# Audio tower on one core: GpSimd rebuilds kept rows and adds in pairs, and the next batch's front is moved inside the four groups of the first multi-head stage

## The chip, the core and the metric

One core of one Trainium2 chip. The metric is the device time of one execution in microseconds. The kernel before: 1732.98 us, median of 3 runs (1730.9 to 1740.69).

## The reference, cut to what matters

Five parts run one after the other on 4 batches of 750 rows with 256 features: an average over time with a product (token embedding), one-head attention, a block of 16-head causal attention beside a routed mixture of experts, windowed 16-head attention, and a quantised feed-forward. The change is in the third:

```
u = layernorm(h)                                   # 4 x 750 x 256
q, k, v = u @ wq, u @ wk, u @ wv                   # 16 heads of 16
attn = softmax(where(causal, q k^T / 4, min))      # in each head
x1 = u + rmsnorm((attn v) @ wo, attn_norm_w)       # dense path, goes on to w1, w3, w2
probs = softmax(u @ router_w); top 2 of 8          # sparse path, rows of u to the experts
h = h + x1 + rmsnorm(ffn(x1), ...) + rmsnorm(experts(u), ...)
```

So the rows `u` of a batch are needed twice: at the front of its attention, and again after its output product, when `x1 = u + ...` is built.

## The kernel before

The stage is `stage_heads` with `local=False` (tiles named `b_...`); the same function with `local=True` (tiles `d_...`) makes the windowed stage. It runs over 4 batches; each has 6 tiles of 125 rows and 4 groups of 4 heads. `PLACES["b"]` and the code that follows it write every step down with a time in units of groups, `Order` (class at the top) sorts the steps of all batches by time, and each engine walks the same sorted list (`Order.run`) and issues its own part of each step. A batch is 4 units long. So the times fix the order on every engine, and semaphores do the rest. `later_...` of an engine shifts a kind of step on that engine alone.

What a batch does, by step name:
- **norm** (L1358): VectorE takes mean and variance of 6 tiles (`bn_stats`, `bn_aggr`), GpSimd raises to the power -0.5 (L1285), VectorE waits for it and writes `u` (L1369).
- **uT**, **qk**, **cut** (L1036, L140 to L142, L1402, L1214, L1301): the rows are turned on TensorE, multiplied with the weights of q and k, and cut in three bf16 parts by ScalarE, VectorE and GpSimd. SyncE writes the parts to DRAM (L991), waits, and loads groups 0 and 1 of the next batch from there as stacked operands (L975); groups 2 and 3 are loaded when the batch before has done with them.
- **router**, **route**, **place**: logits of 8 experts by 36 small products, the two best on VectorE (18 steps), slot numbers, then 12 indirect DMAs by GpSimd that scatter the rows of `u` (L1326).
- **first** (22 units in a group): scores of a group whose maxima VectorE reduces (L1508); **maxima**, **turn**, **max_in** bring them into the operand. These run one group ahead of:
- **second**, **weigh**, **weighed**: scores again with the maximum taken off (L1117), the exponential on ScalarE (L1260), the product with v (L1140), a copy (L1539).
- rows out, during the next batch's group 0: **back**, **oT**, **wo** (L1586), then **rms** (ScalarE squares, GpSimd power, L1337) and **hd**: three VectorE instructions a tile (L1595 multiplies, L1598 adds the kept rows, L1600 adds to `h`), then **hdT** turns the tile (L1175, L1604).
- **keep** (L1356): as the next front overwrites `u` before rows out are done, VectorE copies `u` to `u_kept` just ahead of norm.

TensorE's units outside of second and weigh share 4 PSUM banks in turn: a unit waits until the one four places before it was emptied (`side` in `pe_steps`). Per batch, the front stands in group 1 and 2 of the batch before:

```
steps_of_batch += [(KEEP_AT - GROUPS + 0.001, ("keep", ()))]
steps_of_batch += [(FRONT_AT - GROUPS, ("norm", ()))]
for n in range(2):
    t0 = FRONT_AT + at_["qk"] - GROUPS + at_["qk_each"] * n
    steps_of_batch += over(t0, t0 + at_["qk_by"], [("qk", (n, ec, s)) for s in range(2) for ec in range(KC)])
    steps_of_batch += [(t0 + at_["cut"], ("cut", (n,)))]
```

Batch 0's front (keep to the second cut) is issued from the stage before it, at the places `NEXT_AT`.

Of the kernel before, what the change touches and what calls it, by code (L numbers as in the profile page):

```python
# [6 lines left out]
F32 = mybir.dt.float32  # L7
# [137 lines left out]
def stage_tok_attn(nc, keep, sems, io, h, ident, identb, ready, scratch, cleared, place, end, early):  # L145

    with ExitStack() as stack:
# [329 lines left out]
        def _(dve):  # L477
# [25 lines left out]
            def step(kind, b, args, n_unit):  # L503
# [96 lines left out]
NEXT_AT = (0.04, 0.05, 0.35, 0.45, 0.9, 1.2, 1.3, 1.45, 1.6, 1.9, 2.0, 2.1, 2.25, 2.4, 2.8)  # L600
NEXT_CUTS = (9, 14)
# [3 lines left out]
EARLY_ROOM = 24608  # L605
# [4 lines left out]
    "b": dict(ahead=0.219, firsts=0.60, turn=0.783, max_in=0.943, front=1.487, keep=1.469, rows_out=0.992, normed=1.337,  # L610
              uT0=0.14, uT1=0.30, qk=0.36, qk_each=0.35, qk_by=0.30, cut=0.33, router=1.1, place=1.3,
              later_pe={}, later_act={}, later_dve={}, later_pool={}),
# [13 lines left out]
def stage_heads(nc, keep, m, low, front, io, h, ident, identb, local, routing, scratch, used, q=None, staging=None,  # L626
# [13 lines left out]
    mv = m.sb(f"{L}_mv", [TT, NT, 2], F32)  # L640
    rstd = m.sb(f"{L}_rstd", [TT, NT], F32)
# [33 lines left out]
    else:  # L675
# [16 lines left out]
        r_prob = low.sb("b_r_prob", [TT, NT, E_N], F32)  # L692
# [102 lines left out]
    if not local:  # L795
        steps_of_batch += [(GROUPS + ROWS_OUT_BY, ("rms", ()))]
        steps_of_batch += over(GROUPS + ROWS_OUT_BY, GROUPS + NORMED_BY,
                               [(name, (i - lag,)) for i in range(NT + 1) for name, lag in (("hd", 0), ("hdT", 1))
                                if 0 <= i - lag < NT])
        steps_of_batch += [(KEEP_AT - GROUPS + 0.001, ("keep", ()))]  # L800
# [23 lines left out]
    if local:  # L824
# [6 lines left out]
    c = m.counts(stats=NT, mv=NT, ve=1, rstd=1, u=NT, uT_hi=len(UT), uT_lo=len(UT), rope_mul=16, rope_sum=4,  # L831
# [5 lines left out]
                 rden=NT, o=NT, oT=NT, h=NT, r_max=1, r_sub=1, r_exp=1, r_sum=1, r_inv=1, r_prob=1, top_v=NT,  # L837
                 top_i=NT, route=1, hd_raw=NT, ss=NT, rms_ve=1, rms=1, hd_t=NT,
                 f_row=3 * NT, f_mv=NT + 1, f_pow=1, hd=NT, hdT_hi=NT, hdT_lo=NT, top_f=1, member=2, member_b=1, placing=9, slots=1, hdT_out0=64, hdT_out1=64, hdT_out2=64)
# [175 lines left out]
    def pe_steps(pe):  # L1015
# [11 lines left out]
        def step(kind, b, args, n_unit):  # L1027
# [142 lines left out]
            elif kind == "hdT":  # L1170
                (i,) = args
                pe.wait_ge(c["hd"].sem, at("hd", b, i + 1))
# [108 lines left out]
    def pool_steps(pool):  # L1281
        def step(kind, b, args, n_unit):
            if kind == "norm":
                pool.wait_ge(c["ve"].sem, at("ve", b))
                pool.tensor_tensor(rstd[:], rstd[:], half[:], ALU.pow).then_inc(c["rstd"].sem, 1)  # L1285
# [43 lines left out]
            elif kind == "table" and b == B - 1:  # L1329
                pool.wait_ge(tabled, 1)  # L1330
                for e in range(E_N):
                    pool.indirect_dma_start(scratch["slots"],
                                            bass.IndirectOffsetOnAxis(ap=pad[:, e:e + 1], axis=0),
                                            zero_rows[:], None).then_inc(sent, 16)
            elif kind == "rms":
                pool.wait_ge(c["rms_ve"].sem, at("rms_ve", b))
                pool.tensor_tensor(rms[:], rms[:], half[:], ALU.pow).then_inc(c["rms"].sem, 1)  # L1337
# [3 lines left out]
    def dve_steps(dve):  # L1341
# [8 lines left out]
        def step(kind, b, args, n_unit):  # L1350
# [3 lines left out]
            if kind == "keep":  # L1354
                if b > 0:
                    dve.tensor_copy(u_kept[:], u[:])  # L1356
# [1284 lines left out]
```

## Time and profile before

| what | value |
|---|---|
| median of 3 runs | 1732.98 us |
| the profiled execution | 1733.0 us |
| its span on the core | 1731.2 us |
| mean granted clock of TensorE | 0.895 |
| busy TensorE, VectorE, ScalarE, GpSimd | 83%, 64%, 41%, 16% |
| main part of the stage (first second to the last group's copy) | 312 to 810 us |
| batch 2's period, from copy to copy of group 3 | 426.3 to 561.8 us |

A granted clock of 1.00 is 2.4 GHz and 0.50 is 1.2 GHz. Groups are told by the ends of `b_pv_sb` copies (L1539): of batch 1's four groups they are 460.0, 500.7, 541.3 and 561.8 us. Stretches are in us from the start of the span.

### The profile page before, as it was taken

How to read it: one execution, taken by the hardware profiler on the slowest of the kernel's cores; microseconds unless marked ns; L12 is line 12 of the kernel's file. 1: busy time of each engine (PE TensorE's matmuls, PEld its weight loads, DVE VectorE, ACT ScalarE, POOL GpSimd, SP SyncE). 2: the span in 40 equal slices, each digit the busy share in tenths (PEclk: the TensorE clock that was granted, in tenths of full speed). 3: DMA queues.
4: the chain of work that ended last, by engine and by line, in shares of the span. 5: the costliest groups of instructions: out<-in, count | busy, mean ns of one | idle time of the engine just before them, and what ended most of it. 6: DMA issues, size and time to landing. Idle time of an engine off the chain costs nothing. (4 is left out here: it accounts for less than half of the span.)

```text
span 1731.2 us, 27957 instructions
## 1 busy us (share of the span) xinstructions
PE 1429.5 (83%) x10126; PEld 1092.2 (63%) x10126; DVE 1108.5 (64%) x2472; ACT 704.6 (41%) x1437; POOL 280.8 (16%) x213
## 2 busy tenths in 40 slices
PE   4577877988988988888598999978777988999676
PEld 3467775665565655654486888867664666667436
DVE  5576655766776775682564443567566686867596
ACT  1123140544543544355353554434324433434385
POOL 1111123013013014100000001744102230200000
PEclk8689887989898988889799999988888999999988
DMA  4000026035026026130712333323056342340002
GB/s 136 1 1 1 1 83 156 15 108 144 24 92 169 18 78 171 52 95 17 228 51 71 102 104 98 99 66 122 21 119 210 92 147 70 108 106 6 4 1 72
DMA packets 102584, 141.04 MB, mean 81 GB/s; under 512 B 30467, under 2 KB 91372, under 8 KB 102444
## 3 DMA queue, kind: packets, MB, share of 16 engines
q1 hardware_dynamic: 85644, 120.67, 23.6%
q0 software_dynamic: 12672, 13.45, 2.9%
q10 hardware_dynamic: 4134, 5.13, 1.0%
q8 instruction: 84, 1.38, 0.3%
q14 instruction: 50, 0.41, 0.1%
HBM read 77.27 MB, written 61.27 MB: 80 GB/s over the span
## 5 line engine op out<-in xcount | busy, mean ns | idle before, releaser
L1260 ACT ACTIVATE b_probs<-b_ps 125x500 f32<-125x500 f32 (+1 forms) x352 | 188.2, 569 | 137.3 <-PE b_ps L1121 128.3
L1508 DVE TENSOR_REDUCE b_neg<-b_ps 125x1 f32<-125x500 f32 (+3 forms) x304 | 183.1, 643 | 62.8 <-PE b_ps L1086 59.9
L1081 PE MATMUL b_ps<-b_k_st,b_q_st 96*125 96x500 bf16 (+3 forms) x512 | 142.7, 344 | 23.5 <-DMA b_k_st<-scratch_stacks 15.2
L1260 ACT ACTIVATE d_probs<-d_ps 125x504 f32<-125x504 f32 (+1 forms) x176 | 100.3, 589 | 147.1 <-PE d_ps L1121 129.6
L1117 PE MATMUL b_ps<-b_q_st,b_k_st 99*125 99x500 bf16 (+3 forms) x512 | 142.8, 341 | 9.6 <-ACT b_probs L1260 9.3
L1508 DVE TENSOR_REDUCE d_neg<-d_ps 125x2 f32<-125x504 f32 (+2 forms) x176 | 115.1, 674 | 45.7 <-PE d_ps L1086 45.1
L1081 PEld LDWEIGHTS b_ps<-b_k_st,b_q_st 96*125 96x125 bf16 x512 | 66.6, 153 | 62.9 <-DVE b_neg L1508 16.0
L1140 PE MATMUL b_ps<-b_probs,b_v_ext 125*32 125x238 f32 (+6 forms) x1408 | 102.5, 407 | 0.2
L1117 PEld LDWEIGHTS b_ps<-b_q_st,b_k_st 99*125 99x125 bf16 x512 | 66.0, 148 | 53.1 <-ACT b_probs L1260 35.4
L140 PE MATMUL c_ps<-c_hd,c_dw_hi 128*128 128x500 f32 x192 | 78.6, 410 | 21.1 <-DMA c_hd<-scratch_hdT 10.9
L1081 PE MATMUL d_ps<-d_k_st,d_q_st 96*125 96x252 bf16 (+2 forms) x384 | 75.1, 287 | 21.6 <-DMA d_k_st<-scratch_stacks 15.2
L1117 PE MATMUL d_ps<-d_q_st,d_k_st 99*125 99x252 bf16 (+2 forms) x384 | 72.4, 278 | 23.9 <-ACT d_probs L1260 16.5
L2135 POOL DMA_INDIRECT c_rows<-scratch_slot_out,slot x48 | 62.2, 1297 | 169.8 <-DMA scratch_slot_out<-c_obufs 149.6
L140 PE MATMUL c_ps<-c_ew_hi,c_g_hi 128*128 x216 | 78.6, 364 | 5.3 <-DVE h L2151 3.6
L1081 PEld LDWEIGHTS d_ps<-d_k_st,d_q_st 96*125 96x125 bf16 x384 | 48.4, 147 | 47.2 <-issue 25.4
L141 PE MATMUL c_ps<-c_hd,c_dw_hi 128*128 128x500 f32 x192 | 77.3, 403 | 0.0
L142 PE MATMUL c_ps<-c_hd,c_dw_lo 128*128 128x500 f32 x192 | 77.1, 402 | 0.0
L1117 PEld LDWEIGHTS d_ps<-d_q_st,d_k_st 99*125 99x125 bf16 x384 | 47.6, 142 | 46.4 <-ACT d_probs L1260 24.5
L1121 PE MATMUL b_ps<-b_mask_k,identb 125*125 125x125 bf16 (+2 forms) x304 | 75.3, 248 | 0.0
L141 PE MATMUL c_ps<-c_ew_lo,c_g_hi 128*128 x216 | 73.5, 340 | 0.0
L142 PE MATMUL c_ps<-c_ew_hi,c_g_lo 128*128 x216 | 73.5, 340 | 0.0
L1086 PE MATMUL d_ps<-d_mask_q,identb 125*125 125x504 bf16 (+1 forms) x176 | 71.0, 403 | 0.0
(381 smaller groups left out, 3828.9 us busy)
## 6 DMA issues: line engine op xcount, KB each, us to landing
scratch_stacks<-b_part SPq DMA_DIRECT2D x48, 375.0 KB, 4.3
scratch_stacks<-d_part SPq DMA_DIRECT2D x48, 375.0 KB, 3.9
b_q_st<-scratch_stacks SPq DMA_DIRECT2D x16, 562.5 KB, 5.1
b_k_st<-scratch_stacks SPq DMA_DIRECT2D x16, 562.5 KB, 7.2
d_q_st<-scratch_stacks SPq DMA_DIRECT2D x16, 562.5 KB, 4.8
d_k_st<-scratch_stacks SPq DMA_DIRECT2D x16, 562.5 KB, 6.4
c_xrows<-scratch_slots SPq DMA_DIRECT2D x54, 128.0 KB, 2.1
c_ew_raw<-in_L_ffn_ew_dram SPq DMA_DIRECT2D x24, 256.0 KB, 5.3
```

What stands on the lines that cost most here:

```text
L140: eng.matmul(out, lhs[0], rhs[0], start=first, stop=False)
L141: eng.matmul(out, lhs[0], rhs[1], start=False, stop=False)
L142: return eng.matmul(out, lhs[1], rhs[0], start=False, stop=last)
L1081: mm = pe.matmul(out[:, k], q_st[0:STACK, hh, i * TT:(i + 1) * TT], k_st[0:STACK, hh, k0:k0 + n], start=k == 0, stop=True, skip_group_chec ...
L1086: mm = pe.matmul(out[:, :, n - w:n], identb[:TT, :TT], mask.unsqueeze(1).to_broadcast([TT, per, w]), start=False, stop=True, skip_group_ch ...
L1117: mm = pe.matmul(out[:, e], k_st[0:ROWS, hh, j * TT:(j + 1) * TT], q_st[0:ROWS, hh, q0:q0 + n], start=e == 0, stop=True, skip_group_check= ...
L1121: mm = pe.matmul(out[:, :, 0:w], identb[:TT, :TT], mask_k[:, 0:w].unsqueeze(1).to_broadcast([TT, nh, w]), start=False, stop=True, skip_gro ...
L1140: mm = pe.matmul(ps[32 * e:32 * e + 32, 4 + bank, a0 - s0:a1 - s0], v_ext[:, j, g * HG + e, :], probs[:, (g * NT + j) % 2, e, a0 - q0:a1 - ...
L1260: act.activation(dst, second_out(x, unit), ACT.Exp).then_inc(c["exp"].sem, 1)
L1508: dve.tensor_reduce(dst, ps[:TT, bank, 0:per * n].rearrange("p (m n) -> p m n", n=n), AX_X, ALU.max, negate=True).then_inc(c["maxed"].sem, 1)
L2135: pool.indirect_dma_start(rows[k][:, ring(i)], None, scratch["slot_out"], bass.IndirectOffsetOnAxis(ap=slot[:, k, i:i + 1], axis=0))\
```

## The change

In the first multi-head stage:
- `keep` is no VectorE copy of `u` but a GpSimd step of 6 instructions that compute `u_kept` anew from `h`, mean and `rstd` of the batch, at 1.600 of its own groups. For that `mv` and `rstd` have two buffers, and norm waits for `kept` of two batches before.
- `hd`: still 6 multiplications on VectorE; the addition of the kept rows is made for two tiles at a time (512 elements a partition), and the addition to `h` by GpSimd, for two tiles at a time too. `hdT` comes two steps behind `hd`, not one. `back` of tile 0 waits for the additions to `h` of the batch before.
- The times: norm at 0.931 (on VectorE 0.886) of the batch before in place of 1.487, and with it uT (1.07 to 1.12, was 1.63 to 1.79), qk (1.25 to 1.41 and 1.59 to 1.76, was 1.85 to 2.15 and 2.20 to 2.50), cut (1.58 and 1.92, was 2.18 and 2.53), router (2.0, was 2.59), place (2.35, was 2.79). Firsts are a little closer together, turn and max_in a little later.
- `r_prob` shares memory with `r_sub`; the front that is issued from the stage before has one step less.

```diff
@@ -599,4 +599,4 @@
 
-NEXT_AT = (0.04, 0.05, 0.35, 0.45, 0.9, 1.2, 1.3, 1.45, 1.6, 1.9, 2.0, 2.1, 2.25, 2.4, 2.8)
-NEXT_CUTS = (9, 14)
+NEXT_AT = (0.05, 0.35, 0.45, 0.9, 1.2, 1.3, 1.45, 1.6, 1.9, 2.0, 2.1, 2.25, 2.4, 2.8)
+NEXT_CUTS = (8, 13)
 NEXT_UNITS = 11
@@ -604,3 +604,3 @@
 FRONT_ROOM = 2 * 6016 + 3 * 6016 + 6016
-EARLY_ROOM = 24608
+EARLY_ROOM = 24800
 N_RAW = 3 * KC * D
@@ -609,5 +609,6 @@
 PLACES = {
-    "b": dict(ahead=0.219, firsts=0.60, turn=0.783, max_in=0.943, front=1.487, keep=1.469, rows_out=0.992, normed=1.337,
-              uT0=0.14, uT1=0.30, qk=0.36, qk_each=0.35, qk_by=0.30, cut=0.33, router=1.1, place=1.3,
-              later_pe={}, later_act={}, later_dve={}, later_pool={}),
+    "b": dict(ahead=0.219, firsts=0.557, turn=0.839, max_in=0.964, front=0.931, keep=1.600, rows_out=0.992,
+              normed=1.337, uT0=0.140, uT1=0.187, qk=0.314, qk_each=0.349, qk_by=0.164, cut=0.330, router=1.064,
+              place=1.419, later_pe={}, later_act={"rms": -0.008},
+              later_dve={"norm": -0.045, "turn": 0.065, "route": 0.021}, later_pool={}),
     "d": dict(ahead=0.383, firsts=0.673, turn=1.0, max_in=1.148, front=0.0, keep=-0.051, rows_out=1.42, normed=0.026,
@@ -639,4 +640,4 @@
     stats = m.sb(f"{L}_stats", [TT, NT, 6], F32)
-    mv = m.sb(f"{L}_mv", [TT, NT, 2], F32)
-    rstd = m.sb(f"{L}_rstd", [TT, NT], F32)
+    mv_of = m.sb(f"{L}_mv", [TT, 2, NT, 2], F32)
+    rstd_of = m.sb(f"{L}_rstd", [TT, 2, NT], F32)
     if local:
@@ -691,3 +692,3 @@
         r_exp = low.sb("b_r_exp", [TT, NT, E_N], F32)
-        r_prob = low.sb("b_r_prob", [TT, NT, E_N], F32)
+        r_prob = r_sub
         top_v = low.sb("b_top_v", [TT, NT, E_N], F32)
@@ -797,5 +798,5 @@
         steps_of_batch += over(GROUPS + ROWS_OUT_BY, GROUPS + NORMED_BY,
-                               [(name, (i - lag,)) for i in range(NT + 1) for name, lag in (("hd", 0), ("hdT", 1))
+                               [(name, (i - lag,)) for i in range(NT + 2) for name, lag in (("hd", 0), ("hdT", 2))
                                 if 0 <= i - lag < NT])
-        steps_of_batch += [(KEEP_AT - GROUPS + 0.001, ("keep", ()))]
+        steps_of_batch += [(KEEP_AT, ("keep", ()))]
     steps_of_batch += over(GROUPS, GROUPS + ROWS_OUT_BY, rows_out)
@@ -830,3 +831,3 @@
     LOADS = 2
-    c = m.counts(stats=NT, mv=NT, ve=1, rstd=1, u=NT, uT_hi=len(UT), uT_lo=len(UT), rope_mul=16, rope_sum=4,
+    c = m.counts(stats=NT, mv=NT, ve=1, rstd=1, kept=NT, u=NT, uT_hi=len(UT), uT_lo=len(UT), rope_mul=16, rope_sum=4,
                  part0=2 * SPLITS, rest=2 * SPLITS, part1=2, part2=2, parts_out=16 * 2 * len(SLOTS),
@@ -836,5 +837,5 @@
                  neg_in=48 * GROUPS, sec_mm=GROUPS * N_SEC, exp=GROUPS * N_SEC, pv_mm=GROUPS * NT, pv_sb=GROUPS,
-                 rden=NT, o=NT, oT=NT, h=NT, r_max=1, r_sub=1, r_exp=1, r_sum=1, r_inv=1, r_prob=1, top_v=NT,
+                 rden=NT, o=NT, oT=NT, h=NT if local else NT // 2, r_max=1, r_sub=1, r_exp=1, r_sum=1, r_inv=1, r_prob=1, top_v=NT,
                  top_i=NT, route=1, hd_raw=NT, ss=NT, rms_ve=1, rms=1, hd_t=NT,
-                 f_row=3 * NT, f_mv=NT + 1, f_pow=1, hd=NT, hdT_hi=NT, hdT_lo=NT, top_f=1, member=2, member_b=1, placing=9, slots=1, hdT_out0=64, hdT_out1=64, hdT_out2=64)
+                 f_row=3 * NT, f_mv=NT + 1, f_pow=1, hd=NT // 2, hdT_hi=NT, hdT_lo=NT, top_f=1, member=2, member_b=1, placing=9, slots=1, hdT_out0=64, hdT_out1=64, hdT_out2=64)
 
@@ -1171,3 +1172,3 @@
                 (i,) = args
-                pe.wait_ge(c["hd"].sem, at("hd", b, i + 1))
+                pe.wait_ge(c["hd"].sem, at("hd", b, i // 2 + 1))
                 bank = side(n_unit)
@@ -1283,4 +1284,12 @@
             if kind == "norm":
+                rstd = rstd_of[:, b % 2]
                 pool.wait_ge(c["ve"].sem, at("ve", b))
-                pool.tensor_tensor(rstd[:], rstd[:], half[:], ALU.pow).then_inc(c["rstd"].sem, 1)
+                pool.tensor_tensor(rstd, rstd, half[:], ALU.pow).then_inc(c["rstd"].sem, 1)
+            elif kind == "keep" and b < B - 1:
+                pool.wait_ge(c["hd"].sem, at("hd", b, 0))
+                if b == 0:
+                    pool.wait_ge(c["rstd"].sem, at("rstd", 0))
+                for i in range(NT):
+                    pool.tensor_scalar(u_kept[:, i], h[:, tile_no(b, i), :], mv_of[:, b % 2, i, 0:1],
+                                       rstd_of[:, b % 2, i:i + 1], ALU.subtract, ALU.mult).then_inc(c["kept"].sem, 1)
             elif kind == "cut":
@@ -1334,2 +1343,7 @@
                                             zero_rows[:], None).then_inc(sent, 16)
+            elif kind == "hd" and args[0] % 2:
+                (i,) = args
+                pair, rows = slice(i - 1, i + 1), slice(tile_no(b, i - 1), tile_no(b, i) + 1)
+                pool.wait_ge(c["hd"].sem, at("hd", b, i // 2 + 1))
+                pool.tensor_tensor(h[:, rows, :], hd[:, pair], h[:, rows, :], ALU.add).then_inc(c["h"].sem, 1)
             elif kind == "rms":
@@ -1353,6 +1367,6 @@
                 dve.wait_ge(c["unit_mm"].sem, unit_done(n_unit))
-            if kind == "keep":
-                if b > 0:
-                    dve.tensor_copy(u_kept[:], u[:])
-            elif kind == "norm":
+            if kind == "norm":
+                mv, rstd = mv_of[:, b % 2], rstd_of[:, b % 2]
+                if not local and b >= 2:
+                    dve.wait_ge(c["kept"].sem, at("kept", b - 2))
                 for i in range(NT):
@@ -1363,3 +1377,3 @@
                 dve.wait_ge(c["mv"].sem, at("mv", b))
-                dve.tensor_scalar(rstd[:], mv[:, :, 1], LN_EPS, None, ALU.add).then_inc(c["ve"].sem, 1)
+                dve.tensor_scalar(rstd, mv[:, :, 1], LN_EPS, None, ALU.add).then_inc(c["ve"].sem, 1)
                 dve.wait_ge(c["rstd"].sem, at("rstd", b))
@@ -1541,2 +1555,4 @@
                 (i,) = args
+                if i == 0 and b > 0 and not local:
+                    dve.wait_ge(c["h"].sem, at("h", b, 0))
                 rows = ps[:TT, bank, :].rearrange("p (h w) -> p h w", w=2 * HD)
@@ -1591,11 +1607,12 @@
                 (i,) = args
-                tile = tile_no(b, i)
                 if i == 0:
                     dve.wait_ge(c["rms"].sem, at("rms", b))
+                    if b < B - 1:
+                        dve.wait_ge(c["kept"].sem, at("kept", b))
                 dve.scalar_tensor_tensor(hd[:, i], hd[:, i], rms[:, i:i + 1], norm_w[:], ALU.mult, ALU.mult)\
                    .then_inc(c["hd_t"].sem, 1)
-                dve.wait_ge(c["hd_t"].sem, at("hd_t", b, i + 1))
-                dve.tensor_tensor(hd[:, i], hd[:, i], rows_of(b)[:, i], ALU.add).then_inc(c["hd"].sem, 1)
-                dve.wait_ge(c["hd"].sem, at("hd", b, i + 1))
-                dve.tensor_tensor(h[:, tile, :], hd[:, i], h[:, tile, :], ALU.add).then_inc(c["h"].sem, 1)
+                if i % 2:
+                    dve.wait_ge(c["hd_t"].sem, at("hd_t", b, i + 1))
+                    pair = slice(i - 1, i + 1)
+                    dve.tensor_tensor(hd[:, pair], hd[:, pair], rows_of(b)[:, pair], ALU.add).then_inc(c["hd"].sem, 1)
             elif kind == "hdT":
```

## Rows read from the trace of the kernel before

**Rows 1.** The page of the whole run: busy time of each engine.
```profile
PE 1429.5 (83%) x10126; PEld 1092.2 (63%) x10126; DVE 1108.5 (64%) x2472; ACT 704.6 (41%) x1437; POOL 280.8 (16%) x213
```
**Rows 2.** Stretches: us, busy PE, PEld, DVE, ACT, POOL, clock, DMA share, GB/s.
```profile
426.00:460.00 34.00, 33.49 (x287) 24.18 (x285) 22.16 (x50) 19.58 (x49) 0.70 (x1) 1.00 0.07 17
460.00:501.00 41.00, 31.61 (x232) 20.69 (x233) 33.43 (x81) 16.65 (x34) 1.98 (x2) 0.83 0.13 39
501.00:541.00 40.00, 34.53 (x262) 24.22 (x261) 23.34 (x74) 16.48 (x31) 14.92 (x11) 0.79 0.70 205
```
**Rows 3.** Waits of TensorE from 312 to 810 us: us in total, times, longest.
```profile
PE b_ps L1081 <- DMA b_k_st<-scratch_stacks: 15.2, 3, 5.8
PE b_ps L1036 <- DVE b_u L1369: 12.9, 3, 4.4
```
**Rows 4.** Finer stretches from 455 to 537 us, columns as in rows 2.
```profile
455.00:460.70 5.70, 4.84 (x47) 2.83 (x45) 3.67 (x9) 4.70 (x16) 1.36 (x1) 1.00 0.00 0
460.70:479.80 19.10, 15.25 (x83) 9.22 (x87) 18.52 (x44) 8.95 (x18) 0.00 (x0) 0.73 0.25 75
479.80:486.80 7.00, 2.62 (x29) 1.94 (x22) 5.50 (x21) 1.14 (x4) 1.32 (x1) 0.94 0.06 20
520.10:537.20 17.10, 11.87 (x74) 7.77 (x74) 7.05 (x41) 3.07 (x7) 6.75 (x7) 0.50 0.83 220
527.00:532.00 5.00, 0.34 (x2) 0.21 (x2) 2.14 (x12) 0.22 (x1) 1.67 (x3) 0.50 1.03 264
```
**Rows 5.** TensorE in order of time: start, us, engine, line.
```profile
458.52 0.37 PE L1081 MATMUL b_ps<-b_k_st,b_q_st 96*125 96x500 bf16 x1
...
462.86 0.63 PE L1081 MATMUL b_ps<-b_k_st,b_q_st 96*125 96x500 bf16 x1
```
**Rows 6.** ScalarE's last cut of batch 2's front, in order of time.
```profile
516.33 1.47 ACT L1214 ACTIVATE b_part<-b_rest 128x1500 bf16<-128x1500 f32 x1
```
**Rows 7.** Groups of GpSimd by line, whole run: count, busy us, mean ns, idle before.
```profile
L1301 POOL TENSOR_TENSOR b_part<-b_rest,b_part 128x1500 bf16<-128x1500 f32 x8 | 24.3, 3040 | 116.1 <-ACT b_part L1214 116.1
...
L1316 POOL TENSOR_SCALAR q_wq<-q_raw 128x1024 bf16<-128x1024 f32 x4 | 11.1, 2780 | 28.1 <-ACT q_raw L1236 28.1
```
**Rows 8.** Groups of VectorE by line and shape, 426 to 562 us.
```profile
L1600 DVE TENSOR_TENSOR h<-b_o,h 125x256 f32<-125x256 f32 x6 | 2.5, 425 | 0.2
L1598 DVE TENSOR_TENSOR b_o<-b_o,b_u_kept 125x256 f32<-125x256 f32 x6 | 2.5, 424 | 0.2
...
L1402 DVE TENSOR_TENSOR b_rest<-b_ps,b_part 128x376 f32<-128x376 f32 x4 | 2.2, 550 | 3.6 <-POOL b_part L1301 2.0 <-ACT b_part L1198 1.0 <-issue 0.4
...
L1359 DVE BATCH_NORM_STATS2 b_stats<-h 125x6 f32<-125x256 f32 x6 | 2.1, 411 | 0.0
L1369 DVE TENSOR_SCALAR b_u<-h,b_mv,b_rstd 125x256 f32<-125x256 f32 x6 | 2.0, 408 | 1.4 <-POOL b_rstd L1285 1.4
L1375 DVE TENSOR_TENSOR b_uT_lo<-b_ps,b_uT_hi 128x500 fp32r<-128x500 f32 x3 | 2.0, 671 | 3.4 <-ACT b_uT_hi L1188 3.4
...
L1356 DVE COPY b_u_kept<-b_u 125x1536 f32<-125x1536 f32 x1 | 1.0, 955 | 0.0
...
L1362 DVE BATCH_NORM_AGGREGATE b_mv<-b_stats 125x2 f32<-125x6 f32 x6 | 0.5, 156 | 0.0
```
**Rows 9.** VectorE's addition of 512 elements a partition: ns least, median, most.
```profile
L956 DVE TENSOR_TENSOR d_w_lo<-d_prod,d_w_hi x3: 682/683/683, 1100.1 to 1101.3; 128x512 fp32r<-128x512 f32 x3
```
**Rows 10.** TensorE's weight loads of the q and k products, whole run.
```profile
L140 PEld LDWEIGHTS b_ps<-b_uT_hi,b_w_hi 128*128 128x128 f32 x64 | 12.5, 196 | 7.3 <-issue 6.7
```
**Rows 11.** TensorE before it waits for norm, first and last of its runs.
```profile
477.17 0.37 PE L1117 MATMUL b_ps<-b_q_st,b_k_st 99*125 99x500 bf16 x1
...
480.94 0.32 PE L1117 MATMUL b_ps<-b_q_st,b_k_st 99*125 99x375 bf16 x1
```
**Rows 12.** VectorE beside GpSimd, 1187 to 1192 us, in order of time.
```profile
1188.23 3.69 DVE L2210 SCALAR_TENSOR_TENSOR c_rows<-c_rows,c_rms_m,c_moe_w 125x256 f32<-125x256 f32 x2 [0.23 <-POOL c_rms_m L2118]
...
1188.18 3.05 POOL L1306 TENSOR_TENSOR d_part<-d_rest,d_part 128x1500 bf16<-128x1500 f32 x1
```

## The prediction

> **What bounds the kernel.** I read the page first: TensorE is busy 83% of the span, VectorE 64%, GpSimd 16% [rows 1]. The change touches the first multi-head stage alone, so its stretches come next [rows 2]: a batch takes 34, 41, 40 and 20.5 us for its groups 0 to 3. In group 0 TensorE is busy 33.5 of 34 us at the full clock, and nothing is to be gained there. In groups 1 and 2, which hold the rows out of the batch before and the front of the batch after, it is busy 31.6 of 41 and 34.5 of 40 us, at a clock of 0.83 and 0.79. The waits of TensorE [rows 3] name the holes: for the stacked operands of the next batch (15.2 us in 3 waits) and for `u` (12.9 in 3), one of each in every batch but the last.
>
> The finer stretches [rows 4] say who is late. From 460.7 to 479.8 VectorE is busy 18.5 of 19.1 us and TensorE 15.3: VectorE is the bound, and the clock is 0.73. From 479.8 to 486.8 VectorE makes norm and TensorE stands (2.6 of 7.0). From 520.1 to 537.2 the clock is 0.50 throughout, and from 527 to 532 TensorE has 0.3 us of work and then waits for the load. So there are three places: VectorE's stretch, norm, and the load. Half a clock is dear: the same 500-column product takes 0.37 us at the full clock and 0.63 at half [rows 5], so 1 - 0.37/0.63 = 41% of TensorE's busy time in a half-clock stretch would go with the clock back.
>
> **The load.** The chain to it: ScalarE's cut begins at 516.3 [rows 6], and TensorE moves again at 532.0 when the k operand has landed [rows 4]: 15.7 us, with GpSimd's 3.0 us for the third part [rows 7], the writes and the load. It starts at 2.53 of the groups and is wanted at 2.79. After the change it starts at 1.92, 0.87 of a group ahead; a group 2 will take over 30 us, so 26 us are there for 15.7. In GpSimd's queue the second cut then has behind 1.58 the first cut (3.0 us) and keep (4.2 at most, below) ahead of it: 7.2 us, against (1.92 - 1.58) x 40 = 13.6. In SyncE's queue the load of group 1 waits for the seconds of group 1, which end at about 1.88, so it holds up nothing. The wait goes: -4.5 us a batch (of 5.0; the rest is work and the reply to place). Nothing is late next: the unit behind it waits for its bank alone.
>
> **The clock behind it.** TensorE is busy 11.9 us at half clock from 520.1 to 537.2 [rows 4]; 41% is 4.9 us. The clock falls right behind the router's 36 products of 8 columns, and those stay, so I let a third be lost still: -3 us a batch. Bounds 0 and -4.9.
>
> **VectorE's stretch and norm.** Its solid work from 460.7 to 486.8 lasts 26.1 us. Out of it go the 6 additions to `h` (6 x 0.425 = 2.55), the copy of `u` (0.95) [rows 8], the difference of 6 x 0.424 and 3 pair additions of 0.68 (0.5) [rows 8, 9], and norm as a block, which goes ahead of it to 0.886: 2.1 + 0.5 + 1.4 idle + 2.0 and the epsilon step, 6.2 us [rows 8]. In come 3 uT subtractions (3 x 0.67 = 2.0) and the first four of qk (4 x 0.55 = 2.2) [rows 8]. Left: 26.1 - 10.2 + 4.2 = 20.1 us.
>
> Norm now begins at about 455 of this trace, among the last firsts of group 0. VectorE has 12 us idle in that group (22.2 of 34 busy [rows 2]), but norm is one block, and TensorE can run only four banks ahead: wo and first units, with a second and a weigh between, some 3 us; then it stands about 3 us. VectorE then owes what it did from 455 to 460.7, 3.7 us [rows 4], and after it the 20.1. With 0.5 of port wait (below) it is through at 455 + 6.2 + 3.7 + 20.1 + 0.5 = 485.5, where it now is at 486.8 without uT and qk. By then TensorE has turned the rows and made half of qk: 12 turns and 24 products at the pace of their weight loads of 0.196 us [rows 10], an estimate of 2.4 + 4.7 = 7.1 us. It owes the seconds, the weigh and the turn that now stand from 477.2 to 481.3, 4.1 us [rows 11]. Together 7.1 - 4.1 + 1.3 = 4.3 us ahead. I take **-3 us** a batch, as an engine without a gap on one side always makes some on the other. Bounds: -4.3, and +2 (first rival).
>
> **GpSimd.** An addition of 2 x 256 elements: at 3040/1500 = 2.0 ns an element 1.0 us, at the scalar form's 2780/1024 = 2.7 ns 1.4 us; I take 1.0, as the first row is the same operation. Keep: 6 x 256 elements, 4.2 us at 2.7 ns, 3.1 at 2.0 [rows 7]. Neither is on the path: `u_kept` is wanted 3.4 groups later, `back`, which waits for the additions to `h`, 2.7 groups later. But one thing is. Beside a GpSimd addition of 3.05 us two VectorE instructions with two SBUF inputs each took 3.69 us together, so the first of them lasted until GpSimd was done [rows 12]. hd's multiplication has two such inputs. Of the three pairs of a batch only the first is followed closely by one, behind a reduction of 0.6 us: 0.4 to 0.5 us, between 0 and 3 x 1.4 = 4.2. Keep stands beside reductions and subtractions from PSUM: 0.
>
> The Trainium skill (SBUF — State Buffer, "Who interferes with whom") calls the ports that the two engines share an exclusive lock, held for the whole instruction, against a VectorE instruction with two SBUF inputs while GpSimd reads. By this rule every such meeting costs the rest of the addition, which makes the third rival's time if all meet; the trace agrees (3.69 us for two).
>
> **Sum.** Steady batches (1 and 2): -4.5 - 3 - 3, say -10 each. Batch 0 has no rows out, so VectorE is no bound in it; it has a load wait of 5.8 us [rows 3] and 2 of clock: -8. Batch 3 has no front; its rows out shed 3.05 us of VectorE and pay 0.5: -2. In the tail behind group 3, where hd stands alone, a shorter VectorE chain (1.7 us a pair for 2.6) is eaten by a port wait of up to 1.0 a pair: 0, between -1.5 and +1.5. GpSimd's last addition is hidden by the last hdT. In all -30 from the profiled execution's 1733.0 us, which is the median (1732.98): **1703 us**, and 1691 to 1716 for this case alone. What a measurement of this kernel cannot tell from no change is 0.5%, 8.7 us.
>
> **Rivals.** (1) *Given back, no change.* VectorE's solid stretch grows by waits inside it: now it waits 3.4 us a batch for ScalarE ahead of uT and 1.8 (half of 3.6) ahead of rest [rows 8]. Where these fall into the stretch in which it is the bound, -3 becomes -3 + 5.2, some +2, and with more gaps the clock gives nothing: a steady batch gains 2.5, batch 0 some 2: 1733 - 7 = 1726. For it: exponentials stand ahead of those ScalarE copies. Against: reductions now lie between. Chance 0.17. (2) *Slower.* TensorE is four banks ahead when norm begins in group 0 and stands for the whole 6.2 us, and the clock falls there and stays at half through VectorE's stretch. That costs 3 more for the stand, 5.2 of waits, and 41% of some 15 busy us that now run at the full clock, 6: 14 against the 10.5 won, +3.5 in each of three batches: 1743. It decides from where the stand in group 0 passes 5 us and group 1 takes over 50. Against: in group 0 VectorE waits for TensorE, so TensorE is not ahead. Chance 0.13. (3) *Ports.* Every pair meets a multiplication at GpSimd's slower rate: 4.2 - 0.5 = 3.7 us in each of 3 to 4 batches, 1703 + 12 = 1715. Chance 0.07. (4) *The load wait stays*, as keep delays the cuts: -3 a steady batch and less elsewhere, 1733 - 11 = 1722. Chance 0.05. The forecast has 0.58.
>
> Faster than 1724.3: 0.58 + 0.07 + 0.04 = 0.69. Within: 0.17. Slower than 1741.6: the rest, 0.14, for (2) and what may go wrong beside it. From 1690 to 1737 the range leaves out nearly all of (2) and a twentieth at the fast end.
>
> **What would show it.** No wait at L1081 for `b_k_st`; the loads of groups 0 and 1 issued 15 us or more before the first unit; the clock back at 1.00 soon behind the router; a wait of about 3 us at a wo or first unit of group 0 in place of 4.3 at the turn of `u`; no copy; GpSimd additions of 1.0 to 1.4 us, and one multiplication a batch that is longer than 0.48; a batch's period of about 126 us in place of 135.5. I am wrong if group 1 grows by as much as group 2 shrinks, so that the period stays at 135, or if GpSimd's additions sit between VectorE's instructions in every pair.

## The result, and the profile after

The changed kernel takes 1705.1 us in the median of 4 runs (1703.1 to 1707.1), against 1731.9 us for the kernel before (1728.0 to 1740.7) measured beside it. The ratio is 0.9849, with a 95% interval of 0.9821 to 0.9877: 1.5% faster. The forecast was 1703. The profiled execution has a span of 1702.9 us (before 1731.2), and TensorE's mean granted clock in it is 0.908 (before 0.895).

The page's first part answers to [rows 1]. TensorE has 14 us less of busy time for the same 10126 products, so this much came back through the clock (13.1 of it in this stage). VectorE has 39 instructions fewer, and GpSimd 30 more and 37 us more of work:
```profile
PE 1415.5 (83%) x10126; PEld 1080.7 (63%) x10126; DVE 1097.5 (64%) x2433; ACT 705.8 (41%) x1437; POOL 317.9 (19%) x243
```
The same batch by groups answers to [rows 2] (columns: stretch, its length, busy us and instructions of PE, PEld, DVE, ACT and POOL, clock, DMA share, GB/s):
```profile
420.40:460.90 40.50, 35.13 (x282) 25.15 (x281) 26.55 (x69) 18.79 (x47) 2.69 (x2) 0.92 0.05 12
460.90:499.60 38.70, 33.63 (x274) 23.53 (x272) 28.16 (x57) 21.52 (x41) 15.81 (x11) 1.00 0.43 139
499.60:527.00 27.40, 25.76 (x227) 16.19 (x227) 20.75 (x70) 12.75 (x25) 8.87 (x9) 0.94 0.60 156
527.00:547.50 20.50, 20.09 (x196) 12.32 (x196) 15.81 (x31) 10.63 (x21) 7.03 (x6) 1.00 0.43 118
```
Group 2 gave up 13 us (40.6 to 27.4), group 1 two, group 3 nothing, and group 0 took 6.7 back (33.8 to 40.5): the front of the next batch now begins in it. In all this batch went from 135.5 to 127.1 us at a clock of 0.96 for 0.89; first the line before, then the one after:
```profile
426.30:561.80 135.50, 119.37 (x972) 81.42 (x972) 94.59 (x232) 63.45 (x133) 23.28 (x17) 0.89 0.32 93
420.40:547.50 127.10, 114.61 (x973) 77.18 (x972) 91.27 (x222) 63.69 (x133) 34.40 (x26) 0.96 0.35 99
```
TensorE's busy time shrank by 4.8 us and its idle time by 3.6. All four batches, from the copy that ends one to the copy that ends the next (the first from its first second on), took 114.0, 135.5, 136.7 and 111.4 us before, and take 108.7, 127.1, 127.8 and 106.4: 5.3, 8.4, 8.9 and 5.0 less, 27.6 of the span's 28.3. The stage ahead of them is 0.6 shorter, and the tail behind the last group, where TensorE now waits 5.4 us for the first pair instead of 4.7 for the first tile, 0.6 longer.

The largest waits of TensorE from 305 to 782 us answer to [rows 3] (total, times, longest):
```profile
PE b_ps L1082 <- DVE b_neg L1522: 11.5, 9, 5.2
PE b_ps L1168 <- DVE b_neg L1522: 9.7, 2, 4.9
PE b_ps L1118 <- ACT b_probs L1261: 7.1, 19, 0.5
PE b_ps L1160 <- DVE b_neg_b L1522: 6.3, 1, 6.3
```
The loads (15.2 us) and `u` (12.9) are both gone. In their place stands, within the first two lines, one wait of about 5 us in each of batches 0 to 2, for a bank that VectorE's maximum at L1522 has yet to empty: at a first unit (L1082) in batch 0, at wo (L1168) in batches 1 and 2. The 6.3 us at L1160 stands in batch 3, where VectorE makes the slot tables. Before, 6.0 us stood behind the same step, at a first unit.

The stretches between the groups show where it stands (answers to [rows 4]):
```profile
454.40:461.30 6.90, 5.80 (x25) 3.62 (x26) 5.28 (x13) 1.95 (x6) 1.33 (x1) 0.51 0.00 0
461.30:482.00 20.70, 16.36 (x110) 11.33 (x109) 18.71 (x40) 11.28 (x25) 3.81 (x3) 1.00 0.26 75
482.00:502.20 20.20, 19.48 (x187) 14.59 (x188) 9.06 (x17) 9.89 (x17) 13.32 (x8) 1.00 0.64 218
502.20:505.60 3.40, 3.40 (x14) 2.14 (x14) 2.65 (x7) 1.70 (x4) 0.00 (x0) 0.50 0.24 82
505.60:520.00 14.40, 12.76 (x111) 6.86 (x111) 12.16 (x52) 8.18 (x16) 2.08 (x3) 1.00 0.67 162
```
The clock of this batch is at half in two places only: for 6.9 us behind the stand, and for 3.4 us behind the router, where it stayed at half for 17 us before. The 3.4 us are not the same in every batch: group 2 of the next one has a clock of 0.88 over 28.1 us, which makes 6.7 us at half, an estimate. VectorE is still nearly solid from 461.3 to 482.0 (18.7 of 20.7), at the full clock now. And the timeline gives the steps one by one (start, busy time, instruction, and in brackets the idle time ahead of it):
```profile
448.92 1.71 DVE L1373 BATCH_NORM_STATS2 b_stats<-h 125x6 f32<-125x256 f32 x5
452.86 2.03 DVE L1383 TENSOR_SCALAR b_u<-h,b_mv,b_rstd 125x256 f32<-125x256 f32 x6 [1.48 <-POOL b_rstd L1287]
455.50 2.04 PE L1168 MATMUL b_ps<-b_wo,b_oT 128*125 128x256 f32 x4 [4.86 <-DVE b_neg L1522]
463.09 1.27 POOL L1348 TENSOR_TENSOR h<-b_o,h 125x512 f32<-125x512 f32 x1 [2.83 <-DVE b_o L1617]
463.52 1.13 DVE L1612 SCALAR_TENSOR_TENSOR b_o<-b_o,b_rms,b_norm_w 125x256 f32<-125x256 f32 x1
...
496.35 1.45 ACT L1215 ACTIVATE b_part<-b_rest 128x1500 bf16<-128x1500 f32 x1
505.46 0.43 SPq L976 DMA_DIRECT2D b_k_st<-scratch_stacks  x1
519.84 0.34 PE L1082 MATMUL b_ps<-b_k_st,b_q_st 96*125 96x125 bf16 x3
```
Norm begins at 448.9 and ends at 454.9. TensorE goes on until 450.6 and then stands until 455.5, as the maximum that it waits for comes 0.5 us behind norm. The GpSimd addition takes 1.27 us, and the multiplication beside it lasts 1.13 us for its 0.47, until 0.3 us after GpSimd is done. ScalarE cuts at 496.35, the loads are issued from 505.1 on, and the k operand lands at 512.2: a chain of 15.9 us. The first unit that needs it begins at 519.8, 7.6 us later.

### The profile page after: what moved, and what is told of

It reads as the page before. It is cut to its first block and busy times, and to the rows that moved or that the text cites. A ratio compares the mean times of both kernels' runs of the same rounds, so it can differ in the third digit from the quotient of the medians.

```text
span 1702.9 us, 27954 instructions
## 1 busy us (share of the span) xinstructions
PE 1415.5 (83%) x10126; PEld 1080.7 (63%) x10126; DVE 1097.5 (64%) x2433; ACT 705.8 (41%) x1437; POOL 317.9 (19%) x243
## 5 line engine op out<-in xcount | busy, mean ns | idle before, releaser
L1522 DVE TENSOR_REDUCE b_neg<-b_ps 125x1 f32<-125x500 f32 (+3 forms) x304 | 181.3, 642 | 46.7 <-PE b_ps L1087 43.1
L1082 PE MATMUL b_ps<-b_k_st,b_q_st 96*125 96x500 bf16 (+3 forms) x512 | 143.6, 344 | 12.1 <-DVE b_neg L1522 11.9
L1522 DVE TENSOR_REDUCE d_neg<-d_ps 125x2 f32<-125x504 f32 (+2 forms) x176 | 115.4, 675 | 48.2 <-PE d_ps L1087 47.5
L1082 PEld LDWEIGHTS b_ps<-b_k_st,b_q_st 96*125 96x125 bf16 x512 | 65.3, 148 | 53.6 <-DVE b_neg L1522 29.8
L1141 PE MATMUL b_ps<-b_probs,b_v_ext 125*32 125x238 f32 (+6 forms) x1408 | 93.3, 377 | 0.2
L1082 PE MATMUL d_ps<-d_k_st,d_q_st 96*125 96x252 bf16 (+2 forms) x384 | 74.9, 285 | 20.6 <-DMA d_k_st<-scratch_stacks 15.9
L1082 PEld LDWEIGHTS d_ps<-d_k_st,d_q_st 96*125 96x125 bf16 x384 | 48.0, 146 | 45.8 <-issue 25.4
```

Of the source, the lines that this page charges most:

```text
L1082: mm = pe.matmul(out[:, k], q_st[0:STACK, hh, i * TT:(i + 1) * TT], k_st[0:STACK, hh, k0:k0 + n], start=k == 0, stop=True, skip_group_chec ...
L1141: mm = pe.matmul(ps[32 * e:32 * e + 32, 4 + bank, a0 - s0:a1 - s0], v_ext[:, j, g * HG + e, :], probs[:, (g * NT + j) % 2, e, a0 - q0:a1 - ...
L1522: dve.tensor_reduce(dst, ps[:TT, bank, 0:per * n].rearrange("p (m n) -> p m n", n=n), AX_X, ALU.max, negate=True).then_inc(c["maxed"].sem, 1)
```

## The experiments

They ran on other chips, where the kernel before takes 1737.0 to 1737.7 us, so ratios to it are compared. The changed kernel's own is 0.9850, the mean of 0.9849 above and 0.9851 for its repeat (last experiment), and 0.0010 is 1.7 us.

**The change without its new times.** The work is that of the change (keep on GpSimd, additions by pairs there); the places are those of before.
```
-    "b": dict(ahead=0.219, firsts=0.557, turn=0.839, max_in=0.964, front=0.931, keep=1.600, ...
+    "b": dict(ahead=0.219, firsts=0.60, turn=0.783, max_in=0.943, front=1.487, keep=1.600, ...
```


> The changed kernel with all times of the first multi-head stage put back (front at 1.487, firsts, turn, router and place as before); keep and the pair additions stay on GpSimd. Theory A (the earlier front carries the gain: load wait, clock behind it, norm in the open): only VectorE's relief of 3.05 + 0.95 us in the stretch in which it is the bound stays, so 3 to 4 us a batch in batches 1 to 3: about 1722, and the load waits of 4.3 to 5.8 us and the wait for u are all back. Rival B (the gain is GpSimd's relief of VectorE, the times do little): within 5 us of the changed kernel, 1705 to 1710. Rival C (GpSimd's part is worth nothing or costs, by the port): 1730 or more.

Measured: 1728.1 us, ratio 0.9934 (0.9910 to 0.9958). The waits of the kernel before are back:
```profile
PE b_ps L1081 <- DMA b_k_st<-scratch_stacks: 17.7, 3, 6.7
PE b_ps L1036 <- DVE b_u L1382: 10.5, 3, 3.7
```
The batch shown takes 133.8 us for 135.5; this profiled execution is the slowest of the eight (1731.2). So the work that leaves VectorE, with the step more between `hd` and `hdT`, gives 0.66%, 11.5 us, by itself, and the times give 0.84%, 14.6 us: theory A, which had 1722 on a scale on which the ratio gives 1720.5.

**The times without GpSimd.** Keep and the additions to `h` go to VectorE again, at the new places.
```
-                for i in range(NT):
-                    pool.tensor_scalar(u_kept[:, i], h[:, tile_no(b, i), :], mv_of[:, b % 2, i, 0:1],
+                    for i in range(NT):
+                        dve.tensor_scalar(u_kept[:, i], h[:, tile_no(b, i), :], mv_of[:, b % 2, i, 0:1],
...
-                pool.tensor_tensor(h[:, rows, :], hd[:, pair], h[:, rows, :], ALU.add).then_inc(c["h"].sem, 1)
+                    dve.tensor_tensor(h[:, rows, :], hd[:, pair], h[:, rows, :], ALU.add).then_inc(c["h"].sem, 1)
```


> The changed kernel with keep (6 scalar instructions from h) and the pair additions to h on VectorE again, times as changed. Theory A: VectorE gets back 3 x 0.68 = 2.0 us in its solid stretch of batches 1 to 3 and in the tail, and 6 x 0.41 = 2.4 us of keep at 1.6, where TensorE is the bound; the port waits (0.4 to 0.9 us a batch and up to 1 us a pair in the tail) go: +1 to +2 us a batch, nothing or a gain of 1 to 2 in the tail, 1707 to 1711. Rival B (GpSimd's relief is the gain): 1717 or more. Rival C (GpSimd costs by the port): at or below 1705.

Measured: 1717.4 us, 0.9878 (0.9844 to 0.9913): 5 us over the changed kernel, as the upper end of A has it. The intervals of the two overlap, so this is not clear of no difference. It is less than the 11.5 us that this work and the pairs give together at the old times.

**Only the load late.** Everything as in the changed kernel, but the loads of groups 0 and 1 are issued behind a turn of group 3.
```
-                if n == 1 and b > 0:
+                if local and n == 1 and b > 0:
...
+            elif kind == "turn" and not local and b < B - 1 and args == (3, 0):
+                sp.wait_ge(c["unit_mm"].sem, unit_done(n_unit))
+                sp.wait_ge(c["parts_out"].sem, at("parts_out", b + 1))
+                for g in range(2):
+                    load_group(b + 1, g)
```


> The changed kernel with one thing late: SyncE loads groups 0 and 1 of the next batch only when the turn of group 3 is done on TensorE (2.62 of the groups), as late as before; all compute stays early. Theory A: the load wait of 4 to 6 us is back in three batches, and with it half-clock time ahead of the first unit of the next batch: +4.5 + 3 = 7.5 us a batch, 1705 + 20 = 1725 (with no clock loss 1719). Rival D (the load wait was only one of two that end together, and another takes its place): 1705 to 1712.

Measured: 1728.8 us, 0.9946 (0.9921 to 0.9972), 16.7 us over the changed kernel, 5.6 in each of three batches. The wait is back, and with it half a clock. First the waits, then the stretch of group 2 of the batch shown above, and under it the same group in the repeat of the changed kernel:
```profile
PE b_ps L1087 <- DMA b_k_st<-scratch_stacks: 14.3, 3, 5.1
```
```profile
510.50:546.70 36.20, 29.92 (x227) 19.25 (x227) 20.78 (x70) 12.95 (x25) 14.76 (x14) 0.81 0.51 133
503.50:531.90 28.40, 27.43 (x229) 17.69 (x229) 20.81 (x70) 12.89 (x25) 8.92 (x9) 0.88 0.59 152
```
Group 2 takes 36.2 us at 0.81 where it took 27.4 at 0.94, and 28.4 at 0.88 in the repeat. The profiled execution is the slowest of its seven (1737.9). In its three batches group 2 takes 36.6, 36.2 and 34.4 us; in the two traces of the changed kernel it takes 26.7 to 29.0. That is 8.0 us more in the mean, of which 4.8 are the wait and the rest goes with the clock. By the medians both together are 5.6, so the clock's part is not settled. This one step takes back what the whole set of times had given (14.6 us, with some 6 us of noise on each difference, an estimate from the intervals): **without the early load the new times give nothing**. Their other effects, the stand in group 0 among them, cancel as far as the noise lets one see. That the load in time is enough by itself does not follow; the last experiment asks it.

**Norm in two pieces.** The statistics go 0.25 of a group ahead of the rest of norm, so that VectorE is never gone for the whole of it.
```
+STATS_AHEAD = 0.25
...
+        steps_of_batch += [(FRONT_AT - STATS_AHEAD - GROUPS, ("stats", ()))]
     steps_of_batch += [(FRONT_AT - GROUPS, ("norm", ()))]
...
-            if kind == "norm":
+            if kind in ("norm", "stats"):
```


> The changed kernel with norm in two steps: statistics, aggregates and the power at 0.681 of the groups, the scaling that writes u where norm now stands (0.886). No block of VectorE is then longer than 3 us, and it never waits for GpSimd's power. Theory A (TensorE stands 4.9 us at wo in group 0 because norm is one block of 6.2 us and only four banks lie between the two): the stand shrinks to 1 us or less, the half-clock time behind it goes, -3 to -5 us in three batches: about 1694. Rival E (TensorE must give this time anyway, as VectorE's stretch behind it is the bound and just gets later): within 2 us of 1705, the stand moves to the units behind.

Measured: 1700.6 us, 0.9788 (0.9753 to 0.9824), 0.0062 or 10.8 us under the changed kernel, with an interval apart from that of its repeat. The timeline has the two pieces begin 9 us apart, and wo behind them:
```profile
433.17 2.05 DVE L1377 BATCH_NORM_STATS2 b_stats<-h 125x6 f32<-125x256 f32 x6
...
442.33 2.02 DVE L1388 TENSOR_SCALAR b_u<-h,b_mv,b_rstd 125x256 f32<-125x256 f32 x6
...
444.95 1.10 PE L1171 MATMUL b_ps<-b_wo,b_oT 128*125 128x256 f32 x4 [0.56 <-DVE b_neg L1527]
```
TensorE waits 0.56 us where it stood 4.86, and its four products take 1.10 us, at the full clock, for 2.04. Norm's second piece does not wait for GpSimd's power either (1.5 us). The stand came from norm as one block, as A has it, and it cost 3.6 us a batch.

**Pairs alone.** The kernel before, with hd by pairs and hdT a step later, all on VectorE.
```
-                               [(name, (i - lag,)) for i in range(NT + 1) for name, lag in (("hd", 0), ("hdT", 1))
+                               [(name, (i - lag,)) for i in range(NT + 2) for name, lag in (("hd", 0), ("hdT", 2))
...
-                dve.tensor_tensor(hd[:, i], hd[:, i], rows_of(b)[:, i], ALU.add).then_inc(c["hd"].sem, 1)
+                if i % 2:
...
+                    dve.tensor_tensor(hd[:, pair], hd[:, pair], rows_of(b)[:, pair], ALU.add).then_inc(c["hd"].sem, 1)
```


> The kernel before with one thing of the change: both additions of hd are made for two tiles at a time, on VectorE, and hdT comes two steps behind. Times, copy of u, and VectorE for everything stay. Batch 3, which has no front, became 5.0 us shorter by the change and 4.2 with the old times; forecast had been 2. Theory F (the pairs and the step more of distance do that: the first turned tile no longer waits for VectorE, and the half-clock time behind it goes): batch 3 by 3 to 4 us shorter, batches 1 and 2 by 1 to 3, in all -5 to -9 us, 1723 to 1728. Rival G (it is the addition to h that GpSimd takes off VectorE): only 6 x 0.85 - 6 x 0.68 = 1.0 us a batch, -2 to -4 us, 1729 to 1731, batch 3 under 1.5 us shorter.

Measured: 1732.0 us, 0.9975 (0.9956 to 0.9995), 4.3 us under the kernel before. Batch 3 is 2.6 us shorter. Both lie between what the two theories expected, and the interval of the time reaches into both. Of the first experiment's 11.5 us some 7 are then left for GpSimd's taking of the additions and of the kept rows; these two were not parted, and the difference of two runs carries the noise of both.

**The additions to `h` later.** GpSimd makes them once all multiplications of hd are done, so that none of these meets one (batches 0 to 2).
```
                 pair, rows = slice(i - 1, i + 1), slice(tile_no(b, i - 1), tile_no(b, i) + 1)
+                pool.wait_ge(c["hd_t"].sem, at("hd_t", b, i + 1 if b == B - 1 else NT))
```


> The changed kernel in which GpSimd waits with its first addition to h of batches 0 to 2 until the last multiplication of hd is made, so that no multiplication can stand beside an addition. In the changed kernel one multiplication a batch took 1.13 us in place of 0.47. Theory A: 0.65 us a batch of VectorE's bound stretch come back, at most 2 us of the whole: 1703 to 1705. Rival H (the port is dear, as the additions also hold up pair additions and TensorE behind them): 1698 to 1701.

Measured: 1706.1 us, 0.9835 (0.9795 to 0.9876): 2.6 us under the changed kernel, inside the noise. All six multiplications of the batch are now short; first the changed kernel, then this run:
```profile
L1612 DVE SCALAR_TENSOR_TENSOR b_o<-b_o,b_rms,b_norm_w 125x256 f32<-125x256 f32 x6 | 3.5, 582 | 0.0
L1613 DVE SCALAR_TENSOR_TENSOR b_o<-b_o,b_rms,b_norm_w 125x256 f32<-125x256 f32 x6 | 2.9, 477 | 0.0
```
So it was GpSimd's addition beside it that lengthened the one multiplication. Of the whole time the meetings took 2.6 us by the medians, and by the interval at most some 10, less than the 12 of the third rival.

**Keep made once.** Keep is whole in batch 0 and one tile in batches 1 and 2.
```
-                for i in range(NT):
-                    pool.tensor_scalar(u_kept[:, i], h[:, tile_no(b, i), :], mv_of[:, b % 2, i, 0:1],
+                for i in range(NT if b == 0 else 1):
+                    k = pool.tensor_scalar(u_kept[:, i], h[:, tile_no(b, i), :], mv_of[:, b % 2, i, 0:1],
```


> The changed kernel in which GpSimd computes all 6 kept tiles for batch 0 alone and only the first tile for batches 1 and 2; the other tiles keep the rows of batch 0 (this part of the computation is left out). It takes 2 x 5 x 1.22 = 12.2 us off GpSimd. Theory A (keep lies beside reductions and PSUM subtractions and ahead of a cut that has time): within 1 us of 1705. Rival I (keep between the two cuts is what VectorE's rest waits for: 5.9 us a batch of its waits end with GpSimd's third part): 1702 or less, and those waits shorter in batches 1 and 2.

Measured: 1708.7 us, 0.9827 (0.9793 to 0.9861): 4 us under the changed kernel, which is inside its interval. By the time alone this could be theory I's 3 us. But VectorE's waits for GpSimd's third part, which I has shrink, are 17.4 us in all batches, for 17.5 in the changed kernel. So keep, though far longer than forecast (below), is not what they wait for.

**The slot tables elsewhere.** Batch 3 kept a wait of 6.3 us behind VectorE's making of the tables, the same pattern as norm. On the kernel with norm in two pieces the step goes from 0.3 to 1.8 of the groups:
```
-        steps_of_batch += [..., (0.3, ("table", ()))]
+        steps_of_batch += [..., (1.8, ("table", ()))]
```


> The kernel with norm in two steps, and the tables of slots (22 small VectorE instructions in a row, in batch 3 only) at 1.8 of its groups in place of 0.3. In the changed kernel TensorE stands 6.3 us for them in group 0 of batch 3, with 6.8 us at half clock. Theory: a long block of VectorE costs as norm did, where reductions stand behind it and banks are few; at 1.8 no rows out stand there: 5 to 8 us less than with norm in two steps alone (1700.6 with 1737.7 before), so a ratio to the kernel before of 0.974 to 0.976. Rival: the block costs the same among the firsts of group 3: ratio 0.978 to 0.980.

Measured: 1701.0 us, 0.9789 (0.9757 to 0.9821), nothing against 0.9788. The timeline shows the same stand before another unit:
```profile
731.00 0.58 PE L1085 MATMUL b_ps<-b_k_st,b_q_st 96*125 96x375 bf16 x1 [6.41 <-DVE b_neg L1527]
```
The rival of this run was right: the stand moves with the step, where firsts come behind it. The next run puts it at 3.1, on the changed kernel with norm whole; there the step begins at 753.7 us, 10 us behind the last first of the stage (742.9).
```
-        steps_of_batch += [..., (0.3, ("table", ()))]
+        steps_of_batch += [..., (3.1, ("table", ()))]
```


> The changed kernel with the tables of slots at 3.1 of batch 3's groups in place of 0.3: there no reductions and no rows out stand behind them, and VectorE is busy 1 of 19 us. Theory J (a long block of VectorE costs its length less what four banks cover, wherever units that it must empty stand behind it; without such units it is free): the stand of 6.3 us in group 0 of batch 3 and half-clock time go: -6 to -9 us against the unchanged copy of the changed kernel in this call. Rival (the block at 1.8 gave nothing back, so its place does not matter): within 2 us.

Measured: 1701.1 us, 0.9786 (0.9758 to 0.9814): 0.0064 or 11 us under the changed kernel. J had 6 to 9 us, and the rival within 2, so J's mechanism holds and its size was a little short. Batch 3 (groups 0 to 3) takes 98.8 us where the changed kernel takes 106.4; the two lines are those of this run and of the changed kernel:
```profile
674.10:772.90 98.80, 90.52 (x785) 54.88 (x783) 63.14 (x140) 55.70 (x118) 13.19 (x12) 0.93 0.21 65
```
```profile
675.30:781.70 106.40, 92.26 (x785) 55.82 (x783) 63.02 (x139) 55.75 (x118) 13.18 (x12) 0.92 0.19 59
```

**All three together**: norm in two pieces, the tables at 3.1, the additions later.

> Norm in two steps, GpSimd's additions behind the last multiplication in batches 0 to 2, and the tables at 3.1, together. If the three add up: -10 (norm), -2 (additions), -6 to -9 (tables): ratio to the kernel before 0.973 to 0.975, about 1686 on the scale on which the kernel before takes 1732. If norm's and the tables' gains are one (TensorE's clock and not the stand): 0.977 to 0.979.

Measured: 1688.7 us, 0.9714 (0.9693 to 0.9735). Against the changed kernel that is 0.0136, 23.6 us; the parts alone gave 10.8, 11 and 2.6, so they add up. It is the fastest of this study, a little under the 0.973 to 0.975 expected. Its longest wait from 305 to 762 us is 2.3 us:
```profile
PE b_ps L1121 <- ACT b_probs L1264: 6.5, 17, 0.5
PE b_ps L1179 <- DVE b_o L1623: 6.5, 4, 2.3
PE b_ps L1085 <- DVE b_neg L1528: 6.0, 8, 1.1
```

**The changed kernel again**, unedited, beside these.

> The changed kernel itself, as it is, beside the others on this chip: ratio to the kernel before 0.982 to 0.988, as measured with the result. It makes the differences of the other three plain.

Measured: 1714.0 us, 0.9851 (0.9828 to 0.9873), the ratio of the first measurement.

**The front between the old place and the new.** It asks whether the load in time is enough, wherever the front stands.
```
-    "b": dict(ahead=0.219, firsts=0.557, turn=0.839, max_in=0.964, front=0.931, keep=1.600, ...
+    "b": dict(ahead=0.219, firsts=0.557, turn=0.839, max_in=0.964, front=1.200, keep=1.600, ...
```


> The changed kernel with the whole front 0.269 of a group later (norm at 1.2): the second cut comes at 2.19 and the load, 15.7 us later, still in time for the first unit at 2.79. Norm then stands in the stretch of batches 1 and 2 in which VectorE is busy without a gap, and not in front of it. Theory A (the load's margin decides, more of it is worth nothing; moving norm, uT and qk into group 0 and 1 gives nothing by itself): no load wait, within 4 us of the unchanged copy. Rival K (the early place is itself worth 3 us a batch, as forecast: uT and qk are made in the shadow of VectorE's stretch): 8 us or more slower than the unchanged copy.

Measured: 1736.5 us, 0.9998 (0.9983 to 1.0012): **the whole gain is gone, though no load is waited for** (issued at 523.1, landed at 530.5, the k operand of group 0, ahead of its unit). First the waits, then group 1 and the whole batch (the next batch takes 134.7 us):
```profile
PE b_ps L1082 <- DVE b_neg_b L1522: 16.4, 3, 6.4
...
PE b_ps L1176 <- DVE b_o L1617: 8.7, 6, 2.3
PE b_ps L1082 <- DVE b_rest L1416: 7.7, 3, 2.6
```
```profile
459.70:510.00 50.30, 38.91 (x252) 26.64 (x252) 33.58 (x74) 19.15 (x38) 15.42 (x12) 0.76 0.24 78
425.90:564.40 138.50, 123.18 (x972) 83.43 (x971) 92.38 (x222) 63.80 (x133) 34.36 (x26) 0.88 0.32 90
```
Norm now stands in VectorE's solid stretch in group 1, ahead of firsts of that group; they wait 5 to 6 us for it, then other firsts wait behind a rest that waits for GpSimd's third part, and the clock is 0.76. Theory A is wrong: the load's margin does not decide alone. K had the direction and, with "8 or more", the size. Its reason, uT and qk in the shadow of VectorE's stretch, is not what the waits show: they show norm as a block ahead of units that need VectorE. Which part of the 25.7 us over the changed kernel belongs to norm, to the rest and to the clock was not parted.

## Why the prediction was right, step by step, and where it was off

*The load wait goes* (-4.5): right. The chain takes 15.9 us for the 15.7 forecast, and ends 7.6 us before it is wanted. The loads are issued 14.7 us ahead of the first unit, for 15 or more.

*The clock behind it* (-3): right in kind. Half a clock is left for 3.4 us behind the router in the batch shown, for some 6.7 in the next. By the load's own experiment wait and clock together are 5.6 us a batch in the medians, 8.0 in the profiled execution, for 7.5 forecast. But the clock gave more than this term: TensorE's busy time fell by 4.8 of the batch's 8.4 us. VectorE's stretch, 19.1 us at 0.73 before [rows 4], now runs at 1.00, and no term priced that.

*VectorE's stretch and norm* (-3): the steady batches came near the forecast, but two terms were mis-sized and hide each other, which is luck. The step that missed is the cover of norm: the stand in group 0 was taken at 3 us, because the banks and the work between them were to cover 3 of norm's 6.2. It is 5.2, 4.9 and 4.9 us: TensorE goes on for 1.7 us, and then waits for a maximum behind norm too. The clock falls behind it, for 6.9 us. That was half of rival 2: the stand reached its 5 us in batch 0, but a group 1 of over 50 us is far off (38.7). VectorE, for its part, reached the end of the stretch at 482.3, 33.4 us after norm began (30.5 forecast), with 3.2 us behind norm in which it waited for TensorE. But its relief was worth more than the term: with old times it gave 11.5 us alone in the medians (7 to 16 by the interval), where the terms of batches 1 to 3 come to 8. What was thought won by putting uT and qk in a shadow is not seen on its own, as the late load takes back all that the new times gave.

*Batch 0* (-8, measured -5.3): mis-sized by the same stand. It gave group 2 the load and the clock, and group 2 gave more, 13 us. But the stand of 5.2 us, with half a clock behind it, made group 0 6.2 us longer, and the term had nothing for it. *Batch 3* (-2, measured -5.0): mis-sized the other way. Its batch is 2.6 shorter in the trace of the pairs alone and 4.2 in that of the change with the old times, where the term had 3.05 of VectorE's work less 0.5 for ports. Of the 5.0 us 3.0 are TensorE's busy time, at a clock of 0.92 for 0.88, which the term left out. The errors of batches 0 and 3 nearly cancel.

*Steady batches*: 8.4 and 8.9 for 10 and 10; a period of 127.1 and 127.8 for "about 126". *The tail*: +0.6, within its bounds. Together -28.3 us of span for -30.

*GpSimd*: a pair addition takes 1.27 us, inside 1.0 to 1.4, nearer the upper end. Keep takes 6 x 1.22 = 7.3 us and stands outside its bound of 4.2: 4.8 ns an element, for two operations with operands that differ by partition, where the nearest row had 2.7 for one operation with a constant [rows 7]. Which of these makes it dear was not tried. The room between the cuts held: keep ends at 495.2, and the next third part begins at 497.9, behind ScalarE. So the fourth rival's delay did not come. *Ports*: one multiplication a batch lasts 1.13 us for 0.47, +0.65 for the 0.4 to 0.5 forecast, and with the additions moved it is 0.48 like the others.

The Trainium skill (SBUF — State Buffer, "Who interferes with whom") has a VectorE instruction with two SBUF inputs held off while a GpSimd instruction that reads SBUF and began first is under way. The 1.13 us, which end 0.3 us after GpSimd's addition, agree with it.

The rivals: "given back" saw its waits, but they are small. VectorE waits 5.8 us a batch for GpSimd's third part, for 2.0 in the batch shown before, and TensorE only 2.2 us in three batches for what follows. With the front at 1.200, though, this rival's mechanism and rival 2's take all that the change gives. They were real dangers, decided by the place among the firsts, which the prediction had weighed only in group 0.

## What to carry to other kernels

When the wait that ends last is removed by moving a step earlier, price what stands behind the step at its new place: here a long block of VectorE's in-order work cost nearly its length (4.9 us of stand for 6.0 of norm), wherever TensorE waited for VectorE to empty its banks, and nothing was seen of it where none did. Cutting the block in two, or putting it behind the last of those units, was worth 10.8 and 11 us here, each about as much as all the work taken off VectorE at the old times (11.5). The load in time was needed but not enough: with norm among the firsts of group 1 the whole gain was gone. And a stall can cost more than its length where the clock falls with it: in the profiled execution the late load brought 4.8 us of wait into groups that grew by 8.0, though the medians have 5.6.

## What the runs showed of the hardware

GpSimd's cost depends on the form as well as on the size: (x - m) * r with m and r by partition takes 1.22 us for 125 x 256, 4.8 ns an element, and an addition of 125 x 512 takes 1.27 us, 2.5 ns an element; at 1500 elements a partition the operation is at 2.0 ns [rows 7]. A VectorE multiplication with two SBUF inputs took 1.13 us in place of 0.47 beside such an addition, and 0.48 with the addition moved away. And a stand of TensorE of 5 us was followed by a half clock of 6.9 us, but the 20 us of VectorE-bound work behind it, with TensorE busy 16.4 of 20.7, ran at the full clock; before, the same kind of stretch had 0.73 [rows 4].
